# Streams of eight and eight batches, spread scatters and gathers, and a shorter hand-over in an attention and mixture-of-experts kernel

## The diff under test

- The streams are batches 0 to 7 and 8 to 15, 23 units each. Six S slots come first, then the first stream, then the second with two S slots among it, then eight S slots. So the first stream ends at slot 28 instead of 34, and the second at slot 53 instead of 59.
- The zero tails of the first stream, sent by the sync engine at the end of the attention's iteration 15, go out in the midst of iteration 13. The first two turned tiles of the shared expert are loaded before the attention ends, into a buffer of the attention. The transposes of the gate rows, 12 in a row at the start of the second block, go four to each of slots 0, 1 and 2; the logits of batch 13 move to slot 1.
- VectorE clips the half G in all slots; GpSimd clips L alone, up to slot 28.
- The remaining scatters are issued two in a slot (slots 3 to 6 and 11 to 18) and three in a slot (from 20) instead of four. The zero tails of the second stream go out two in a slot. The gathers keep four in a slot, now from slots 32 and 57 (before, 39 and 63), and each such slot's wait for that slot's first product. The last gates' steps, the splits of the weights and some other steps stand in other slots.
- GpSimd takes the root of the variance for two batches at once, except for the last two.

```diff
-SPAN = 10
+SPAN = 8
...
+        self.ROT = sb("ROT", [P, 2, N], F32)
+        self.XTL = self.ROT
+        self.xtl_loaded = [sem(f"xtl_loaded{i}") for i in range(2)]
...
-    def scatter(self, pool, b, k):
+    def scatter(self, pool, b, k, chunks=range(QC)):
 
         p = b.c // 2
         pool.wait_ge(self.gate_step, p * GATE_STEPS + GATE_STEPS)
         pool.wait_ge(self.xn2_ready, b.done(1, 1))
-        for qc in range(QC):
+        for qc in chunks:
...
+                if t.c == SPAN + 5:
+                    for i in range(4):
+                        sp.wait_ge(scattered[i], SCATTERED[0][i] * 16 * QC * TOPK)
+                    sp.wait_ge(ends.count_kept, 2)
+                    for e in range(NE):
+                        row = sp.value_load(ends.CNTI[0:1, e:e + 1], min_val=ROOM * e, max_val=ROOM * e + SPAN * N)
+                        zero_tail(XG[0][bass.ds(row, TILE), :])
...
-                if t.c == SPAN + 5:
-                    for i in range(4):
-                        sp.wait_ge(scattered[i], SCATTERED[0][i] * 16 * QC * TOPK)
-                    sp.wait_ge(ends.count_kept, 2)
-                    for e in range(NE):
-                        row = sp.value_load(ends.CNTI[0:1, e:e + 1], min_val=ROOM * e, max_val=ROOM * e + SPAN * N)
-                        zero_tail(XG[0][bass.ds(row, TILE), :])
+                if t.c == B - 1:
+                    for w in range(2):
+                        sp.wait_ge(part1[w], B)
+                        sp.wait_ge(resid[w], B)
+                    for b in range(2):
+                        sp.wait_ge(ends.xT2_stored[b], 16)
+                        ends.load_turned(sp, b)
...
-                if s == 15 and old.live:
+                if s == 15 and old.live and t.c < B - 1:
...
-            ends.read_logits(dve, Batch(B - 3), misc_bank("lg"))
...
-        nc.vector.tensor_copy(EXPERT[:, units], UNIT[:, 0:UNITS[st]]).then_inc(expert_ready, 1)
+        nc.vector.tensor_scalar(EXPERT[:, units], UNIT[:, 0:UNITS[st]], float(NE - 1), None, ALU.min).then_inc(expert_ready, 1)
...
-        SPLITS = 2
+        SPLIT_AT = (0, 2, 4, 6, 7, 8)
         RANKED = 19
         TABLE_AT = 20
-        FRONT = 8
+        FRONT, MIXED = 6, 2
         PACE = 4
 
         ORDER = [("S", b) for b in range(FRONT)] + [("R", i) for i in range(UNITS[0])]
         shared = iter(range(FRONT, B))
+        EVERY = UNITS[1] // (MIXED + 1)
         for i in range(UNITS[1]):
             ORDER.append(("R", UNITS[0] + i))
-            if i % 3 == 2:
+            if i % EVERY == EVERY - 1 and i // EVERY < MIXED:
...
-        END = max(FINISH) + 6
+        GROUPS = [(b, b + 1) for b in range(0, B - 2, 2)] + [(B - 2,), (B - 1,)]
+        GROUP_OF = [next(g for g, group in enumerate(GROUPS) if b in group) for b in range(B)]
+        ROOT_AT = [FINISH[group[-1]] + 2 for group in GROUPS]
+        SCALE_AT = [ROOT_AT[GROUP_OF[b]] + 1 + b - GROUPS[GROUP_OF[b]][0] for b in range(B)]
+        END = max(SCALE_AT) + 3
...
         def wait_clip(eng, p, gl):
-            if pool_clips(p):
-                eng.wait_ge(clip_pool[gl], p + 1)
+            if gl == 0:
+                eng.wait_ge(clip_dve[0], p + 1)
+            elif pool_clips(p):
+                eng.wait_ge(clip_pool, p + 1)
             else:
-                eng.wait_ge(clip_dve[gl], p - LAST[0])
+                eng.wait_ge(clip_dve[1], p - LAST[0])
...
-            def zero_tails():
-                for i in range(4):
-                    sp.wait_ge(scattered[i], SCATTERED[1][i] * 16 * GATHERS)
-                sp.wait_ge(count_ready, 2)
-                for e in range(NE):
-                    row = sp.value_load(ends.CNTI[0:1, e:e + 1], min_val=ROOM * e, max_val=ROOM * e + SPAN * N)
-                    sp.dma_start(XG[1][bass.ds(row, TILE), :].rearrange("(p q) c -> p q c", q=QC),
-                                 ZERO[:].rearrange("p (q c) -> p q c", q=QC)).then_inc(zero_filled, 16)
+            def zero_tail(e):
+                if e == 0:
+                    sp.wait_ge(count_ready, 2)
+                row = sp.value_load(ends.CNTI[0:1, e:e + 1], min_val=ROOM * e, max_val=ROOM * e + SPAN * N)
+                sp.dma_start(XG[1][bass.ds(row, TILE), :].rearrange("(p q) c -> p q c", q=QC),
+                             ZERO[:].rearrange("p (q c) -> p q c", q=QC)).then_inc(zero_filled, 16)
 
             def load_turned(b):
                 if b >= 2:
                     sp.wait_ge(xh_ready, SLOT_S[b - 2] + 1)
                     sp.wait_ge(xl_ready, SLOT_S[b - 2] + 1)
-                if b in (0, B - 2):
+                if b == B - 2:
                     for i in range(2):
-                        sp.wait_ge(ends.xT2_stored[i], 16 * (B // 2 - (b == 0)))
-                sp.dma_start(XTL[:, b % 2, :], XTD[b]).then_inc(xtl_loaded[b % 2], 16)
+                        sp.wait_ge(ends.xT2_stored[i], 16 * (B // 2))
+                if b >= 2:
+                    ends.load_turned(sp, b)
...
-                if p == SLOT_R[UNITS[0]] - 6:
-                    zero_tails()
+                if RANKED < p <= RANKED + 4:
+                    for e in (2 * (p - RANKED) - 2, 2 * (p - RANKED) - 1):
+                        zero_tail(e)
...
+                if p < QC - 1:
+                    if due(p):
+                        pe.wait_ge(cwT_ready, p)
+                    turn_gates(p, psX)
+                if p == 1:
+                    pe.wait_ge(ends.y_ready, B)
+                    ends.logits(pe, Batch(B - 3), psG)
...
-            for g in range(QC - 1):
-                turn_gates(g, psH[g])
             ends.turn_heads(pe, Batch(B - 1), 3, psG)
             take(0)
...
-                if p in (4, 5):
-                    for n in range(6 * p - 17, 6 * p - 11):
-                        ends.gate(dve, six, n)
                 if p == 5:
                     ends.statistics2(dve, last)
                     ends.moments2(dve, last)
-                    for n in (19, 20, 21):
-                        ends.gate(dve, six, n)
                 if p == 6:
                     ends.read_logits(dve, other, psG)
-                if p == 8:
+                    for n in range(7, 13):
+                        ends.gate(dve, six, n)
+                if p == 7:
+                    for n in range(13, 22):
+                        ends.gate(dve, six, n)
+                if p == 9:
                     for n in range(22, 27):
                         ends.rank(dve, six, n, psG)
-                if p == 12:
...
-            ends.normalise(dve, Batch(B - 1), 3, psG)
             weights_low(0, NE)
             turn(0)
+            ends.normalise(dve, Batch(B - 1), 3, psG)
             for p in range(END):
                 turn(p + 1)
                 if p < ALL:
                     products(p, 0)
-                    if not pool_clips(p):
-                        clip(p, 0)
-                if p - 3 in FINISH:
-                    shift(FINISH.index(p - 3))
+                    clip(p, 0)
+                if p in SCALE_AT:
+                    shift(SCALE_AT.index(p))
                 if 0 <= p - 1 < ALL:
                     act_out(p - 1)
                 if p < ALL:
                     products(p, 1)
                     if not pool_clips(p):
                         clip(p, 1)
-                for e in range(SPLITS * p, min(SPLITS * p + SPLITS, NE)):
-                    weights_low(e + 1, e)
+                if p + 1 < len(SPLIT_AT):
+                    for e in range(SPLIT_AT[p], SPLIT_AT[p + 1]):
+                        weights_low(e + 1, e)
...
-            def clip(p, gl):
-                pool.wait_ge(gl_ready, 2 * p + gl + 1)
-                T = (G, L)[gl]
-                nc.gpsimd.tensor_scalar(T[:, p % 2, :], T[:, p % 2, :], LIMIT, -LIMIT if gl else -BIG, ALU.min,
-                                        ALU.max).then_inc(clip_pool[gl], 1)
+            def clip(p):
+                pool.wait_ge(gl_ready, 2 * p + 2)
+                nc.gpsimd.tensor_scalar(L[:, p % 2, :], L[:, p % 2, :], LIMIT, -LIMIT, ALU.min, ALU.max).then_inc(clip_pool, 1)
+
+            def scatters(b, first, n):
+
+                for at in range(first, min(first + n, GATHERS * (1 if b == B - 5 else 2))):
+                    ends.scatter(pool, Batch(b + at // GATHERS), at // QC % TOPK, (at % QC,))
+
+            def drain(p):
+
+                last, other = Batch(B - 1), Batch(B - 2)
+                if p == 0:
+                    ends.rsqrt2(pool, other)
+                    ends.normalise2(pool, other)
+                if p == 2:
+                    ends.rsqrt1(pool, last)
+                    ends.add_normed(pool, last)
+                if p == 5:
+                    ends.gate_scores(pool, B // 2 - 2)
+                if 3 <= p < 7:
+                    scatters(B - 5, 2 * (p - 3), 2)
+                if p == 7:
+                    ends.rsqrt2(pool, last)
+                    ends.normalise2(pool, last)
+                if 11 <= p < 19:
```

(129 more changed lines are left out.)

12 lines of the change are left out of this document (5 added, 7 removed).

## The program it belongs to

```python
x = x + layernorm(attention(layernorm(x)))          # x: 16 x 512 x 128
xt = layernorm(x).reshape(-1, 128)
scores = softmax(xt @ gate_w.T)
idx = top_k(scores + gate_b, 2)
cw = sum(one_hot(idx, 8) * scores[idx], axis=1)
def swiglu(h):
    g, l = minimum(h[..., ::2], 7), clip(h[..., 1::2], -7, 7)
    return g * sigmoid(1.702 * g) * (l + 1)
a = swiglu((xt @ w1[e].T + b1[e]) * (xt @ w3[e].T + b3[e]))   # for each expert e
routed = sum over e of cw[:, e] * (a @ w2[e].T + b2[e])
shared = swiglu((xt @ sw1.T + sb1) * (xt @ sw3.T + sb3)) @ sw2.T + sb2
x = x + layernorm(routed + shared)
```

## Where the time went without the edit

| | before |
|---|---|
| median of 3 runs | 1321.32 us (1321.13 to 1323.26) |
| the profiled execution | 1321.42 us, span 1319.6 us |
| TensorE busy | 1076.0 us (82%) |
| VectorE busy | 1059.3 us (80%) |
| ScalarE busy | 945.2 us (72%) |
| GpSimd busy | 888.4 us (67%) |
| 920 to 960 us: TensorE, VectorE, ScalarE, GpSimd busy | 36.42, 27.53, 27.00, 24.42 us |
| 1080 to 1120 us: the same | 40.00, 32.64, 36.21, 22.13 us |
| 1160 to 1200 us: the same | 29.15, 35.06, 28.23, 32.66 us |
| 1260 to 1280 us: the same | 0.00, 5.79, 1.65, 15.38 us |
| chain that ended last, 820 to 1320 us | gathers 22.3%, scatters 6.1% |

### Profiler output for the unedited kernel

One profiled execution on the slowest core, in us unless ns is written; L12 is line 12 of the kernel. 1 busy time (PEld: TensorE's weight loads), 2 busy tenths in 40 slices (PEclk: granted clock), 3 DMA queues, 4 the chain that ended last, 5 costly groups with the idle time before them and its releaser, 6 DMA issues. The chain is left out here.

```text
span 1319.6 us, 22253 instructions
## 1 busy us (share of the span) xinstructions
PE 1076.0 (82%) x6504; PEld 461.3 (35%) x6504; DVE 1059.3 (80%) x2443; ACT 945.2 (72%) x1752; POOL 888.4 (67%) x1184
## 2 busy tenths in 40 slices
PE   1499999999999999999999998977879789877500
PEld 0122222232232322222222222325668668555300
DVE  1498899999999999999999999716648568889633
ACT  1128888887888888888888888876679668767401
POOL 5445456756688788788788785536575635888475
PEclk9559999999999999999999999998899989999955
DMA  2563342342342433332433432022133344445212
GB/s 68 115 151 109 78 106 67 83 111 59 99 103 80 124 92 91 104 99 83 107 100 79 107 92 58 19 99 64 56 120 129 120 152 149 132 131 145 80 49 76
DMA packets 108984, 128.22 MB, mean 97 GB/s; under 512 B 14224, under 2 KB 81844, under 8 KB 108596
## 3 DMA queue, kind: packets, MB, share of 16 engines
q1 hardware_dynamic: 98848, 105.94, 29.4%
q0 software_dynamic: 8192, 16.79, 4.8%
q10 hardware_dynamic: 1824, 4.06, 0.8%
HBM read 58.85 MB, written 59.51 MB: 90 GB/s over the span
## 5 line engine op out<-in xcount | busy, mean ns | idle before, releaser
L1064 DVE TENSOR_REDUCE MX<-psS 128x1 f32<-128x512 f32 x1024 | 650.8, 681 | 62.3 <-PE psS L744 56.7
L959 ACT ACTIVATE PR<-psST 128x512 f32<-128x512 f32 x986 | 535.6, 600 | 113.1 <-PE psST L732 112.1
L744 PE MATMUL psS<-KS,QS 48*128 48x512 bf16 x1024 | 366.0, 400 | 36.2 <-DMA KS<-scratch_parts 23.9
L732 PE MATMUL psST<-QS,KS 51*128 51x512 bf16 x986 | 336.5, 385 | 37.8 <-ACT PR L959 21.5
L758 PE MATMUL psPV<-PR,V 128*32 128x512 f32 x2048 | 273.1, 605 | 6.8 <-ACT SHARED L873 1.5
L732 PEld LDWEIGHTS psST<-QS,KS 51*128 51x128 bf16 x986 | 78.9, 93 | 389.2 <-ACT PR L959 372.8
L1916 POOL DMA_INDIRECT SHARED<-scratch_y,FROM x128 | 130.7, 1021 | 37.8 <-issue 34.6
L456 POOL DMA_INDIRECT scratch_x<-XN,POSI x128 | 130.3, 1018 | 36.4 <-issue 35.6
L744 PEld LDWEIGHTS psS<-KS,QS 48*128 48x128 bf16 x1024 | 87.5, 93 | 90.9 <-DVE MX L1064 61.0
L1485 PE MATMUL psH<-XH,WS 128*128 128x512 f32 x163 | 72.8, 447 | 4.6 <-DVE XL L1683 4.6
L758 PEld LDWEIGHTS psPV<-PR,V 128*32 128x32 f32 x2048 | 40.8, 108 | 78.8 <-issue 59.8
(11 more groups left out here) (213 smaller groups left out, 1996.3 us busy)
## 6 DMA issues: line engine op xcount, KB each, us to landing
scratch_parts<-PT SPq DMA_DIRECT2D x192, 128.0 KB, 2.4
QS<-scratch_parts SPq DMA_DIRECT2D x64, 192.0 KB, 3.5
KS<-scratch_parts SPq DMA_DIRECT2D x64, 192.0 KB, 4.7
XR<-scratch_x SPq DMA_DIRECT2D x46, 256.0 KB, 2.9
scratch_y<-YR SPq DMA_DIRECT2D x46, 256.0 KB, 2.0
RES<-EL SPq DMA_DIRECT2D x64, 128.0 KB, 2.1
scratch_x<-ZERO SPq DMA_DIRECT2D x18, 256.0 KB, 2.2
X<-in_x SPq DMA_DIRECT2D x16, 256.0 KB, 5.1
```

What stands on the lines that cost most here:

```text
L732: nc.tensor.matmul(bank(st_banks(t), k)[:], KS[t.par][rows, h // 2, kc * P:(kc + 1) * P], QS[t.par][rows, h // 2, :], start=True, stop=Tru ...
L744: nc.tensor.matmul(bank(psS, k)[:], QS[b.par][rows, h // 2, qc * P:(qc + 1) * P], KS[b.par][rows, h // 2, :], start=True, stop=True).then_ ...
L959: nc.scalar.activation(PR[:, s % 2, j, :], bank(st_banks(t), k)[:], ACT.Exp, scale=SCALE).then_inc(st_exp, 1)
L1064: nc.vector.tensor_reduce(out=MX[:, qc, h:h + 1], in_=bank(psS, k)[:], axis=AX.X, op=ALU.max).then_inc(s_max, 1)
```

## Measured

The edit saved 1.5% of the run time.

The changed kernel takes 1303.23 us (median of 6 runs, 1302.19 to 1304.83) against 1322.79 us for the kernel before on the same chip: a ratio of 0.9853, with a 95% interval of 0.9839 to 0.9867. It is 1.5% faster, and 17 us slower than predicted, just outside the range.

A forecast was written before the change was run, and what follows sets the result against it. The limit was taken to move by stage: hand-over, GpSimd's scatters (7.16 us a slot) or TensorE (4.12), then GpSimd's gathers. 1321.3 - 7 - 15 - 7 - 7 = about 1285 us; predicted 1286, between 1273 and 1302.

The forecast's parts named there:

- The attention keeps its pace: Attention ahead of the hand-over: claimed unchanged in pace, with no term in the sum of gains.
- the prediction's 8 us for them: Slower case: mid-iteration zero tails delay attention transfers 8 us, slots stretch 0.8 us each; 1338 us; slower by over 0.2%: 0.04.
- The hand-over gives 7 us: Between attention and slots: earlier zero tails, first tiles loaded in advance and spread transposes save about 7 us.
- Scatters of four make slots of 7.16 us, and spreading them with the moved clip gives 15: Eight slots with four scatters: spreading and one clip save some 20 us; VectorE's clips and bunched gate steps return perhaps 5.
- roots and order 7: Slots with gathers: roots for two batches at once give some 5 us, the more even order of work about 2.
- Of the 64 gathers 20 hide in the last five slots, so the tail loses 7: Tail: 44 gathers left instead of 48, saving 5 us, plus some 2 us of waiting for a store.

## Review

### Why the prediction was wrong

The direction was right and the gain half of the forecast: 19.6 us instead of 36. Four things were said.

**"The attention keeps its pace": wrong, by 7.8 us.** This is the first step that failed, a cost put at nothing. With eight batches in the first stream, its table is worked out two iterations earlier, in one where GpSimd still rotates queries and keys. A 128x64 VectorE step with both inputs in SBUF took 4.07 us instead of 0.21, until GpSimd paused, and with the slower matmuls behind it the attention fell back by 5.9 us. The other 1.8 us were there long before; in the four kernels with streams of ten and six, whose attention has one program, this early delay was 0.2 to 1.9 us, so it differs from run to run. With the table moved by one iteration alone the step took 0.21 us and the kernel 1295.8 us instead of 1303.2. Moving instead the zero tails, which the prediction had named as the danger to the attention, left the delay where it was; that the prediction's 8 us for them come near the 7.8 measured is chance. The Trainium skill, page "SBUF — State Buffer", section "Who interferes with whom", says that a VectorE instruction with two SBUF inputs contends with a GpSimd instruction that reads SBUF. Its section "SBUF: two separate sides" adds that whichever of the two starts first gets the shared port pair for the whole instruction. The trace agrees that the two contend. It does not show that order: by its row the small step started 0.27 us ahead of GpSimd's first operation and lasted until the third of them had ended, 3.7 us after the first began. GpSimd was in a scatter when the step started (769.66 to 770.61 us), so which of them asked first stays open; but three operations in a row did go ahead of the step. Where one operation of GpSimd stood alone, the wait was for that one: in the kernel before a step of 128x80 started 0.14 us behind a tensor_tensor of 1.28 us and ended 0.1 us behind it, after 1.24 us instead of 0.22.

**"The hand-over gives 7 us": right.** It went from 12.2 to 5.2 us.

**"Scatters of four make slots of 7.16 us, and spreading them with the moved clip gives 15; roots and order 7": the sum nearly right, its parts not.** From the first slot's output to the last one's the kernel gained 20.7 us where 22 were forecast; that the sum came out is in part luck, since a gain and a cost that it left out met in it. With bunches of four alone put back it took 1304.7 us, with both clips alone 1306.5; in the kernel with streams of ten and six both together cost 13.0 us, and the period of 7.17 us was back. The gain left out: the kernel before sent eight zero tails of the second stream in a bunch, which held back the loads of rows; put back in the kernel with ten and six it cost 9.6 us. The cost left out: in the even split the second stream's rows come too late for slots 27 and 28, which took 16.5 us together against 10.9 with ten and six. The roots for two batches at once saved little: a double one takes 1.67 us against 1.03, and with the pauses around it GpSimd lost 1.90 us for it against 1.27 for a single one, or 0.6 us less for each pair of batches. The first double root is where GpSimd's lag behind its gathers came due, in the longest slot of all (12.8 us), as VectorE's timeline shows:

```profile
1111.63 0.24 DVE L1797 SCALAR_TENSOR_TENSOR SH<-MV,RS 128x4 f32<-128x4 f32 x1 [5.07 <-POOL RS L1982]
```

**"Of the 64 gathers 20 hide in the last five slots, so the tail loses 7": wrong, by 8 us.** This is the second step that failed, an overlap taken for complete. The prediction let each of these slots last as long as its four gathers, 5.3 us. But nothing in a shared slot waits for gathers; the five slots took 22.3 us, 4.5 each, and GpSimd fell behind. When VectorE wrote the last slot's output 16 gathers had been issued, and 48 were left, just as many as before. They took 65.0 us, against 64.8. From that output to the end it was 79.7 us, against 78.6. Together this is the miss: attention 7.8, tail 8.1, slots 1.3, and 0.7 us by which the first slot got longer; 17.9 of 36 us.

**The main cause of the measured outcome.** The change is two things of opposite sign. The even split costs 26 us: with streams of ten and six, and all else as changed, the kernel took 1277.2 us instead of 1303.2. Behind the second stream's first gather GpSimd alone sets the end, 87.6 us for 64 gathers against 68.4 for 48, and that first gather came no earlier for the split (293.8 us behind the first slot's output, against 293.6); that is 19.2 us, and the table's step is 5.9 more. All the rest of the change gains 46.5 us (1277.2 against 1323.7 us for the kernel before on the same chip), and of this the runs show 13.0 for spread scatters with the clip on VectorE, 9.8 for the shared slots behind the last routed unit, 9.6 for zero tails spread over slots, and the traces 7.0 for the hand-over. Some 7 us are in none of them; whether they come from the other moved steps or from parts that help each other was not tried.

### What to carry to other kernels

Look for the instruction behind which one engine alone sets the end, here the second stream's first gather, and count two things only: how early it comes, and how much that engine has to do behind it. Work of other engines placed beside it costs little (a gather took 1.4 us beside slots and 1.25 alone) but doesn't shorten it, and a split that moves work behind it is paid in full. A part undone alone may seem to be worth nothing because a wait behind it covers the loss: here bunches of four set the slots back by 7.7 us and the end by 1.4. So look in the trace at the stage itself, or undo the part in a kernel that has no such wait. And when a small step moves to another place in the program, look at what the other engines do there.

### What the runs showed of the hardware

- A VectorE tensor_tensor of 128x64 with both inputs in SBUF took 4.07 to 4.08 us in five kernels beside GpSimd's tensor_tensor operations (1.25 us each, back to back); the same step took 0.21 to 0.36 us everywhere else; beside GpSimd it did not get in between the first and the third operation. Not every operation of GpSimd has this effect: a like step of the same table (764.74 us, changed kernel) took 0.21 us though GpSimd was in a tensor_scalar from 764.69 to 765.54 us.
- An undisturbed gather takes 1.25 us from one issue to the next. Beside running slots it is about 1.4: 16 of them took 22.6 us.
- GpSimd's power of -0.5 took 1.03 us for 128x4 and 1.67 us for 128x8.
- Where TensorE had stood 5.7 us for rows (kernel before, from 1063.8 us), the first matmuls after it were busy 0.63 us each, against 0.39 or 0.40 ahead of the pause; the granted clock of 1040 to 1080 us was 0.87 on average, of two levels at 2.4 and 1.2 GHz. Each wait for rows thus costs more than its own length.
